# Mixture layer on one core: three wide units run on early-known rows while the last query block is routed, and x1 loaded into the sums' place

### Which function is being tuned?

```python
def gnn(h, adj):                       # h = layernorm(x)
    q, k, v = h @ Wq.T, h @ Wk.T, h @ Wv.T
    mask = adj.T
    attn = softmax(where(mask, q @ k.T, -1e30), axis=1)
    return where(mask, attn, 0.0) @ v

def ffn(h):                            # h = layernorm(x1)
    weights, indices = top_k(h @ gate_w.T, 2)
    weights = softmax(weights)
    for e in range(8):
        y = (silu(h @ w1[e].T) * (h @ w3[e].T)) @ w2[e].T
        out = out + combine[:, e:e + 1] * y
    return out

x1 = x + gnn(layernorm(x), adj)
return x1 + ffn(layernorm(x1))
```

### What was edited?

The two program blocks become one, and the memory of the second lies over that of the first. After 13 of the 16 query blocks VectorE picks the expert with the most rows so far; its weights are loaded into the last expert's place and split (w1 and w3 on ScalarE and VectorE, w2 on GpSimd), and three wide units of its rows are placed ahead of all others. TensorE runs them behind the last product of the attention, with the last block's gate behind the first of them and its ranks within the second; the tables of the other units are made by VectorE between the hidden products of the second. The last expert's own weights are loaded and split later, so that GpSimd splits 25 pieces of weights. SyncE loads x1 into the parts from unit 20 on, and the gathers of lower rows add to it. The work on result rows (`combine`) starts at wide unit 15 instead of 8 and has two more wide operations.

The diff, cut to its core:

```diff
+FIRSTS = 3
...
+    COMBINE = WIDES * 3 // 5
+    OWN_AT = COMBINE + 5
...
+    KNOWN = 13
...
+        def memory_free(eng):
+
+            eng.wait_ge(s_scores, STEPS)
+            eng.wait_ge(s_evac, STEPS)
+            eng.wait_ge(s_max_t, BLOCKS)
+
+        place_1.close()
...
+        w_both = sb("w_both", [P, E, 2, 3 * DC * H], fp16)
+        w_all = [w_both[:, :, h, :] for h in range(2)]
...
             def first_weights():
+                sp.wait_ge(s_soon, 1)
+                e = sp.value_load(kept["first_eid"][0:1, 0:1], min_val=0, max_val=E - 1)
                 sp.wait_ge(s_mask, STEPS)
                 sp.wait_ge(s_mrow_ps, BLOCKS)
-                for i in range(3):
-                    load_piece(sp, weights, stage, i, s_first_w)
+                for k in range(STAGES):
+                    sp.dma_start(stage[:, k, :].rearrange("p (c n) -> p c n", n=weights[k].shape[2]),
+                                 weights[k][bass.ds(e, 1)].rearrange("e (c p) n -> p (e c) n", p=P)
+                                 ).then_inc(s_first_w[k], 16)
...
+                if n == GROUPS:
+                    memory_free(sp)
+                    for r in range(2):
+                        sp.wait_ge(s_scatter[r], 16 * TOP * QT * ((KNOWN + 1 - r) // 2))
+                    for u in range(FIRSTS):
+                        load(u)
                 step(n, PASSES)
+            sp.wait_ge(s_tables, 1)
+            for r in range(2):
+                sp.wait_ge(s_scatter[r], 16 * TOP * QT * BLOCKS // 2)
             sp.wait_ge(s_const, FILLED)
-            pad(sp, range(0, E // 2))
-            for r in range(2):
-                sp.wait_ge(s_x1_out[r], 16 * BLOCKS // 2)
-            for i in range(3):
-                sp.wait_ge(s_first_w[i], 16)
-            sp.wait_ge(s_pad, 16 * E)
-            sp.wait_ge(s_fill, 16 * FILLS)
+            for u in range(FIRSTS, NU):
+                if u == PADDED:
+                    pad(sp, range(E))
+                if u == WIDES:
+                    sp.wait_ge(s_pad, 16 * E)
+                if u == OWN_AT:
+                    sp.wait_ge(s_rows, 1)
+                    sp.wait_ge(s_split, 3 * (PIECES + 1))
+                if u >= OWN_AT and u - OWN_AT < PARTS:
+                    sp.dma_start(x1_part(u - OWN_AT), x1_t[:, part_tiles(u - OWN_AT), :]
+                                 ).then_inc(s_x1_in[u - OWN_AT], 16)
+                load(u)
+            for i in range(PARTS):
+                sp.wait_ge(s_high_in[i], 16 * PW)
+                sp.dma_start(out_t[:, part_tiles(i), :], x1_part(i)).then_inc(s_fin, 16)
+            sp.wait_ge(s_fin, 16 * PARTS)
...
-            for it in range(BLOCKS // 2 + 1):
+            for it in range(BLOCKS // 2 - 1):
                 pair(it)
-            for r in range(2):
-                pool.wait_ge(s_scatter[r], 16 * TOP * QT * BLOCKS // 2)
+            second_norm(BLOCKS - 2)
+            scatter(BLOCKS - 3, 1)
...
+            def piece(i):
+                e, k = divmod(i, 3)
+                if e == E - 1 and k == 0:
+                    pool.wait_ge(s_y_ps, FIRSTS)
+                pool.wait_ge(s_stage[i % STAGES], 16 * (i // STAGES + 1))
+                split(staged(i, k), e, k)
+                if i + STAGES < PIECES:
+                    load_piece(pool, weights, stage, i + STAGES, s_stage)
+                if k >= 1:
+                    pool.sem_inc(s_ready_13 if k == 1 else s_ready_2, 1)
+
+            memory_free(pool)
+            pool.wait_ge(s_first_w[2], 16)
+            split(staged(2, 2), E - 1, 2)
+            pool.sem_inc(s_first_2, 1)
+            load_piece(pool, weights, stage, 2, s_stage)
+            second_norm(BLOCKS - 1)
+            for k in range(2):
+                pool.wait_ge(s_ehi, k + 1)
+                pool.wait_ge(s_elo, k + 1)
+                load_piece(pool, weights, stage, k, s_stage)
+            scatter(BLOCKS - 2, 0)
+            pool.wait_ge(s_pv, STEPS)
+            piece(0)
+            scatter(BLOCKS - 1, 1)
+            for i in range(1, PIECES):
+                piece(i)
+            pool.wait_ge(s_need, 1)
+
+            def units_written(i, k):
+
+                n = pool.value_load(need[0:1, i, k:k + 1], min_val=1, max_val=NU)
+                pool.compute_val(n * 16)
+                pool.wait_ge(s_rows, 1)
+                pool.wait_ge(s_ys, n * 16)
+
+            def low_rows(i):
+                units_written(i, 0)
+                pool.wait_ge(s_x1_in[i], 16)
+                for t in range(PW):
+                    pool.indirect_dma_start(x1_part(i)[:, t, :], None, ys_d,
+                                            bass.IndirectOffsetOnAxis(ap=y_at[:, 0, i * PW + t:i * PW + t + 1], axis=0),
+                                            compute_op=ALU.add).then_inc(s_low_in[i], 16)
+
+            def add_high(i):
+                units_written(i, 1)
+                pool.wait_ge(s_low_in[i], 16 * PW)
+                for t in range(PW):
+                    pool.indirect_dma_start(x1_part(i)[:, t, :], None, ys_d,
+                                            bass.IndirectOffsetOnAxis(ap=y_at[:, 1, i * PW + t:i * PW + t + 1], axis=0),
+                                            compute_op=ALU.add).then_inc(s_high_in[i], 16)
+
+            for i in range(PARTS):
+                low_rows(i)
+            for i in range(PARTS):
+                add_high(i)
...
+            for n in range(12):
+                step(n, PASSES)
...
+            held = {u: E - 1 for u in range(FIRSTS)}
+            for b in range(WIDES):
+                begun(b)
+                for hc in range(HC):
+                    first_wide(b, hc, held[b])
+                    if b + 1 >= FIRSTS and hc == HC - 1:
+                        if b + 1 == FIRSTS:
+                            pe.wait_ge(s_tables, 1)
+                        held[b + 1] = expert(b + 1)
+                    if hc >= S2_LAG:
+                        second_wide(b, hc - S2_LAG, held[b])
+                    elif b >= 1:
+                        second_wide(b - 1, HC - S2_LAG + hc, held[b - 1])
+                    if b == 1 and hc == 1:
+                        ranks(BLOCKS - 1)
+                if b == 0:
+                    gate(BLOCKS - 1)
...
+            for n in range(10):
+                step(n, PASSES)
+            memory_free(act)
+            for k in range(2):
+                act.wait_ge(s_first_w[k], 16)
+                act.activation(split_form(w_all[0], E - 1, k), staged(k, k), ACT.Copy, scale=W_SCALE).then_inc(s_ehi, 1)
+            for n in range(10, 14):
+                step(n, PASSES)
             act.activation(scrap[:, :], col(EXP_SCALE), ACT.Silu)
...
+                    if b == 0 and hc == 0:
+                        step(14, PASSES)
+                    if b == 1 and hc == 1:
+                        step(19, PASSES)
...
+            def first_experts(part):
+
+                if part == 0:
+                    link(dve.tensor_scalar(region_k, expert_ids[:, :], float(REGION), None, ALU.mult))
+                    link(dve.tensor_tensor(known, next_row[:, :], region_k, ALU.subtract))
+                if part == 1:
+                    link(dve.max(known_top, known))
...
+                if part == 6:
+                    dve.tensor_copy(kept["row0"][:, 0:FIRSTS], most_row[:, 1:1 + FIRSTS]).then_inc(s_soon, 1)
...
+            for n in range(11):
+                if n < 4:
+                    first_experts(n + 3)
+                step(n, PASSES)
...
+                dve.wait_ge(s_ehi, k + 1)
+                dve.scalar_tensor_tensor(split_form(w_all[1], E - 1, k), staged(k, k), W_SCALE,
+                                         split_form(w_all[0], E - 1, k), ALU.mult, ALU.subtract).then_inc(s_elo, 1)
+            for n in range(11, 13):
...
+                    k = b * HC + hc
+                    if k < 2:
+                        step(13 + k, PASSES)
+                    if k == HC:
+                        step(18, PASSES)
+                    if k == HC + 2:
+                        step(20, PASSES)
+                    if HC + 3 <= k < HC + 6:
+                        for part in range((k - HC - 3) * 7, min((k - HC - 2) * 7, 19)):
+                            table(part)
+                    if b >= COMBINE:
+                        combine((b - COMBINE) * HC + hc)
...
-            def low_rows(i):
-                units_written(i, 0)
-                for t in range(PW):
-                    pool.indirect_dma_start(x1_part(i)[:, t, :], None, ys_d,
-                                            bass.IndirectOffsetOnAxis(ap=y_at[:, 0, i * PW + t:i * PW + t + 1], axis=0)
-                                            ).then_inc(s_low_in[i], 16)
-
-            def add_own(i):
-                pool.wait_ge(s_low_in[i], 16 * PW)
-                pool.dma_start(x1_part(i), x1_t[:, tiles(i), :], accum_op=ALU.add).then_inc(s_x1_in[i], 16)
```

(274 more changed lines are left out.)

645 lines of the change are left out of this document (223 added, 422 removed).

### What does the profiler show before the change?

One profiled execution on the slowest core, in us unless ns is written; L12 is line 12 of the kernel. 1 busy time (PEld: TensorE's weight loads), 2 busy tenths in 40 slices (PEclk: granted clock), 3 DMA queues, 4 the chain that ended last, 5 costly groups with the idle time before them and its releaser, 6 DMA issues. The chain is left out here.

```text
span 1287.2 us, 29278 instructions
## 1 busy us (share of the span) xinstructions
PE 1191.8 (93%) x10676; PEld 1011.8 (79%) x10676; DVE 938.4 (73%) x1702; ACT 676.3 (53%) x1070; POOL 448.9 (35%) x373
## 2 busy tenths in 40 slices
PE   1899999999999999999999986299989999999995
PEld 1788888888888888888888865288868888866663
DVE  4879999999999999999999985433494333344442
ACT  2846666666666666666656654234434344345452
POOL 3500004302320330232033137589997000440486
PEclk7999999999999999999999998599999999999998
DMA  9601022112221220220221031455543212482498
GB/s 316 212 19 49 15 53 67 43 59 51 59 61 33 69 77 15 75 69 28 62 63 43 10 116 56 125 149 162 149 135 91 48 42 51 103 153 42 102 155 187
DMA packets 155655, 109.93 MB, mean 85 GB/s; under 512 B 70720, under 2 KB 148800, under 8 KB 155520
## 3 DMA queue, kind: packets, MB, share of 16 engines
q1 hardware_dynamic: 128208, 60.17, 18.5%
q0 software_dynamic: 16912, 38.02, 12.2%
q10 hardware_dynamic: 10400, 9.87, 2.3%
HBM read 57.49 MB, written 37.03 MB: 73 GB/s over the span
## 5 line engine op out<-in xcount | busy, mean ns | idle before, releaser
L621 PE MATMUL ps_out<-val_hi,p_hi 128*128 128x257 f16 x1024 | 282.6, 276 | 4.9 <-DVE x_io L881 4.1
L621 PE MATMUL ps_out<-val_hi,p_lo 128*128 128x257 f16 x1024 | 280.4, 274 | 0.0
L594 PE MATMUL ps_scores<-qT_hi,kT_lo 128*128 128x256 f16 x1024 | 279.1, 273 | 0.0
L594 PE MATMUL ps_scores<-qT_lo,kT_hi 128*128 128x256 f16 x1024 | 279.1, 273 | 0.0
L594 PE MATMUL ps_scores<-qT_hi,kT_hi 128*128 128x256 f16 x1024 | 279.0, 272 | 0.0
L621 PE MATMUL ps_out<-val_lo,p_hi 128*128 128x256 f16 x1024 | 278.9, 272 | 0.0
L1531 DVE SCALAR_TENSOR_TENSOR ps_ab<-act_a,ps_ab 128x256 f32<-128x256 f32 x213 | 91.4, 429 | 243.7 <-ACT act_a L1462 243.3
L771 ACT ACTIVATE e_sb<-t_sb,scales 128x1024 f32<-128x1024 f32 x128 | 147.2, 1150 | 169.5 <-DVE t_sb L1016 169.4
L1333 PE MATMUL ps_ab<-xs_both,w_hi 128*128 128x256 f16 x1200 | 206.1, 274 | 21.6 <-DVEq L1527 21.6
L452 POOL TENSOR_SCALAR rstd<-mv 128x2 f32<-128x2 f32 x16 | 14.5, 903 | 555.1 <-DVE mv L894 555.1
L1462 ACT ACTIVATE act_a<-ps_ab 128x256 f32<-128x256 f32 x213 | 81.8, 384 | 233.7 <-PE ps_ab L1333 189.4
(11 more groups left out here) (223 smaller groups left out, 2144.9 us busy)
## 6 DMA issues: line engine op xcount, KB each, us to landing
stage<-in_adj SPq DMA_DIRECT2D x64, 256.0 KB, 2.9
stage<-in_w_t POOLq DMA_DIRECT2D x21, 768.0 KB, 5.3
ys_d<-zero SPq DMA_DIRECT2D x7, 1152.0 KB, 11.4
ys_d<-y_sb ACTq DMA_DIRECT2D x25, 256.0 KB
t_sb<-in_x SPq DMA_DIRECT2D x8, 512.0 KB, 8.2
x_io<-in_x SPq DMA_DIRECT2D x16, 256.0 KB, 3.5
x_d<-x_io SPq DMA_DIRECT2D x16, 256.0 KB, 2.2
ys_d<-y_sb ACTq DMA_DIRECT2D x21, 128.0 KB
```

What stands on the lines that cost most here:

```text
L594: last = pe.matmul(ps_s[n % 2][:, s, :], kT[a][:, c, kt * P:(kt + 1) * P], q_t[w][:, r, c, :], start=(i == 0), stop=(i == len(terms) - 1))
L621: last = pe.matmul(ps_o[q][:, 0:width], (p_hi, p_lo)[a][:, slot, s * QB + q * P:s * QB + (q + 1) * P], val[w][:, kt, 0:width], start=(g == ...
```

### How long did it take before?

| what | value |
| --- | --- |
| median of 3 runs | 1287.44 us (1287.27 to 1288.18) |
| profiled execution | 1288.89 us, span 1287.2 us |
| TensorE busy | 1191.8 us, 93% of the span |
| VectorE, ScalarE, GpSimd busy | 938.4, 676.3, 448.9 us |
| products of the wide units in the chain of waits | 14% (w1 and w3) and 7% (w2) of the span |
| DMA traffic | 109.93 MB, mean 85 GB/s |

### What was expected?

TensorE was taken to bound the kernel before and after, standing still between attention and wide units. The sum 30.6 + 1 + 1.5 - 6.5, about 27 us gained, gave 1260.5 us, range 1252 to 1270.

### Faster or slower?

New time over old: 0.983, so faster.

The changed kernel takes 1264.86 us (median of 4 runs, 1264.42 to 1266.98) against 1287.36 us (now the median of 4 runs) for the kernel before on the same chip: a ratio of 0.983, 95% interval 0.9813 to 0.9847, or 22.5 us less.

The account below looks back on a forecast made before the run.

Parts of the forecast that it names:

- The hole and the first unit: TensorE's 34.8 us hole between attention and wide units: three early units cover it, first at about 797 us, gaining 30.6 us.
- Routing among the units: Last block's normalising, choosing and some twenty table steps between hidden products, beside GpSimd's splitting: a cost of 5 to 8 us.
- the weights of the fourth unit come just in time: Behind the three early wide units: the fourth unit's weights were claimed to arrive just in time; no size given.
- Work on result rows: VectorE's combine work among the wide units: still partly overlaps GpSimd's splitting, so no change.
- The end: GpSimd's last gathers: without two x1 adds, the 9.0 us before 32 higher gathers become 4 x 1.85, some 1.5 us less.
- The clock: TensorE's restart after the hole, at granted clock 0.64 over 4 us: a shorter hole returns about 1 us.
- The forecast's strongest way to a slower kernel: Reordered experts put last lower rows nearer the narrow units' end; with 59 us of gathers behind, about 1293 us; slower: 0.03.

### Why was the prediction right in the time, and where its sum was not?

1260.5 us were forecast, in a range of 1252 to 1270 us; 1264.86 us were measured. The gain, forecast at 27 us, is 22.5 us. Two terms of the sum were wrong by 8 to 9 us each, in opposite directions. That the time still fell into the range is luck: with the work on result rows left at its old place, which the forecast held to change nothing, the changed kernel took 1274.99 us, outside the range.

- **The main cause.** The gain has two parts. With the work on result rows alone moved from wide unit 8 to wide unit 15, behind GpSimd's splitting of weights, the kernel before fell from 1288.43 to 1279.97 us (8.5 us). With this move taken back, the changed kernel took 1274.99 us, 13.4 us under the kernel before: that is what the three early units bring, with the one program block and the new way of x1. No run took these apart; in the kernel before no engine had an operation for nearly 8 us at the border of its two blocks, so a part of the 13.4 us may come from the one block alone.
- **The hole and the first unit.** Right. The last product of the attention was to be followed by the first wide unit at about 797 us; it was 797.97 us, 29.6 us earlier than before. A wide unit was put at 10.8 us; in the trace six hidden products take 11.8 us where nothing waits. Nothing hung on that, as three units cover the hole of 34.8 us either way.
- **Routing among the units, put at 5 to 8 us.** This term was mis-sized: from the first hidden product to the 15th the lead falls from 27.8 to 12.4 us, by 15.4 us. About 8.5 us of it is one place: the last steps of the unit tables ran on VectorE while GpSimd began to split its second piece of weights, took 8.7 us, held the next hidden product, and TensorE waited 7.22 us and went on at a granted clock of 0.50. With GpSimd made to wait until the tables were done, the steps took 1.9 us and the kernel 1258.39 us. Of the rest, 3.6 us were lost up to the 8th product and 3.0 us in the step behind it, told below. The stretching was in the profile before, on larger operations; the forecast took the loss of TensorE there as the price for some twenty steps, and not the length that each step in turn can reach, most of a splitting operation of 1.5 to 3.1 us. That the weights of the fourth unit come just in time was right: TensorE had no wait for them.
- **The start of the early units** was slowed in the same way. With their w2 split on ScalarE and VectorE and not on GpSimd, two small operations of VectorE fell from 2.17 and 2.67 us to 0.17 and 0.18 us, the first unit started 3.9 us earlier, and the kernel took 1262.33 us.
- **A smaller loss** was not in the sum: ScalarE loads a function table for the block's exponentials (1.28 us at 819.80 us) and again for the hidden activation (1.28 us at 823.13 us), and the lead falls by 3.0 us from the 8th to the 9th hidden product, where these loads and the result of the first unit stand in ScalarE's order ahead of its next activation. The Trainium skill, page "ScalarE: Activation LUTs", section "What ACT_TABLE_LOAD costs", gives about 1283 ns for a load, and the trace agrees with 1.28 us. No run took these loads away.
- **Work on result rows, forecast as "no change" because it would still partly overlap the splitting.** This step was wrong: a term put at nothing was worth 8.5 us. The work started at 996 us, and the splitting ended at 999.86 us; its operations of 128x512 took 0.68 us, against 1.86 and 2.80 us before, and TensorE lost nearly nothing there. The losses above had a share in this: with GpSimd waiting for the tables the work started at 988 us, beside a splitting that lasted until 1003.7 us, its operations took up to 2.81 us, and 2.4 us of the lead were lost there.
- **The end, 1.5 us from the x1 adds taken off GpSimd.** From the start of the last four lower gathers to the first higher one it is 9.08 us after and 9.03 us before, so this term gave nothing. The four gathers do follow one another every 1.84 us, as forecast, but GpSimd then stood idle for 2.01 us, until 0.7 us behind the landing of one more narrow unit's result. By these times the higher gathers waited for that result, and not only for GpSimd's own work; no run shows it by itself. The 32 higher gathers took 58.73 us against 59.50 us, and the other traces split the same way: 58.73 us in all that load x1 by SyncE, 59.74 us in the kernel before with only the work on result rows moved. So about 0.8 us came from another place than the forecast said. No run tried the way of x1 alone.
- **The clock, put at 1 us back,** came back not at all. Before, TensorE restarted once at a low clock (0.64 over the 4 us from 828 us); after, it fell behind three waits, of 4.03, 3.54 and 7.22 us (0.69 at 796 to 800 us, 0.60 at 808 to 812 us, 0.50 at 840 to 844 us).
- **The forecast's strongest way to a slower kernel**, lower rows written nearer the end of the narrow units, did not come about: the last four lower gathers start 22.7 us earlier, just as the narrow units do.

That VectorE and GpSimd stretch one another is read in these rows: two operations of VectorE on 1x154 elements need 0.52 us alone and 3.00 us beside a splitting, while the hidden products, which read one operand from PSUM, take 0.43 us in both places. The Trainium skill, page "SBUF — State Buffer", section "Who interferes with whom", says that a VectorE instruction with two SBUF inputs contends with a GpSimd instruction that reads SBUF, that the later one blocks until the first is done, and that one with at most one SBUF input, outside the two-port modes, does not contend. These rows agree. The cast of 1x43, with a single input, was held too: 2.18 us, until GpSimd's operation beside it ended, against 0.17 us with GpSimd waiting; in which mode it ran the trace does not show. The runs show that the stretching goes when the splitting is taken away; they do not show by themselves which port it is.

### What carries over to other kernels?

When a chain of tiny VectorE operations stands between products that TensorE waits for, look at what GpSimd does in that very stretch: here one wait on GpSimd was worth some 6.5 us, though it delayed the splitting that the work on result rows then met. When work is moved into a hole, count separately what else the change moves; a constant that shifted other work behind GpSimd's splitting gave 8.5 us by itself, more than half as much as all the rest of the change (13.4 us). Compare two traces at equal work (the start of the nth product), since that shows lost and regained time that the totals hide.

### What did the runs show of the hardware that was not expected?

GpSimd is held up just as VectorE is: two operations of 128x16 that take 0.53 us together while VectorE is idle took 8.36 us beside VectorE's back-to-back operations of 128x1024, in the changed kernel:

```profile
777.15 8.36 POOL L662 TENSOR_SCALAR rows<-ex,ex_sum 128x16 f32<-128x16 f32 x2
...
823.16 0.53 POOL L662 TENSOR_SCALAR rows<-ex,ex_sum 128x16 f32<-128x16 f32 x2
```

VectorE's operations there took 1.2 us each, so GpSimd waited through several of them. The kernel before has the same stretch (8.35 us at 775.75 us), so it is no part of the gain. In the changed kernel GpSimd went on from there with hardly a pause, through its scatter, to the early units' w2, which it split only from 791.8 us on, beside VectorE's own splitting; that it would have split them earlier without this stretch is not shown by a run.
